# A Mamba-2 block and a mixture of experts on one core: head order, output weight on GpSimd, last chunk by hand, routing order

## Chip, cores and metric

One core of a Trainium2 chip runs the whole program: 2048 tokens of width 512 (four sequences of 512), in one launch. The metric is the device time in microseconds (us) from the start to the end of the program.

## The reference

The first layer is a Mamba-2 mixer with a residual, the second a routed mixture of experts with a shared expert and a residual. Cut to what matters here:

```python
# mixer: 64 heads of 16, state 128, chunks of 128 tokens
zxbcdt = layernorm(x) @ W_in + b_in            # z 1024 | xBC 1280 | dt 64
xBC = silu(depthwise_conv4(xBC) + conv_b)
dt = clip(softplus(dt + dt_bias), 1e-3, 1e-1);  a = -exp(A_log)
a_cum = cumsum(a * dt)                          # within a chunk
L = exp(a_cum[l] - a_cum[s]) for l >= s         # per head, 128 x 128
y = (C B^T * L) @ (x * dt) + exp(a_cum) * C @ state + D * x
y = rmsnorm(y * silu(z)) * norm_w
x2 = x + y @ W_out + b_out
# mixture: 32 experts in 4 groups, 2 groups kept, 4 experts chosen, capacity 128
h = layernorm(x2); scores = sigmoid(h @ gate_w.T); ...top groups, top 4, weights, slots...
out = x2 + sum_k w_k * expert_k(h) + shared_expert(h)
```

## The kernel before

The program has two stages with a barrier of all engines between them. `mamba_stage` works on 16 chunks of 128 tokens, four to a sequence. `moe_stage` does the routing (four batches of four chunks) and the shared expert of chunks 0 to 9 beside it, then 32 experts, then the rest of the shared expert and the sums.

No planner orders the work: each engine has a block (`@block.sync`, `gpsimd`, `scalar`, `vector`, `tensor`) in which a function `step(s)` calls the pieces of several chunks in a fixed order, and the engines meet in semaphores. A chunk n is spread over the steps n-2 to n+2. So `step(s)` of TensorE (line 1300) projects chunk s and s+1 while it does the diagonal blocks, states and output projection of chunk s-1. An engine works its list strictly in order: a wait holds all that stands behind it.

What the change and the prediction touch:

- **Parameters.** ScalarE's queue loads eight small rows (line 575 on). TensorE first turns `rows` and `drow` (lines 1106, 1108) and waits for VectorE's copy `cols` of them (`vset`, line 1109) before anything else, then turns the first normed chunk (`turn_xn`, 1119). `parameters()` on VectorE (991) prepares the convolution weights; in its middle it waits for three rows spread over all partitions (`heads_in`, 999). ScalarE waits for the same rows (586) before its list begins with the copy of `xnT` (607).
- **Step lengths.** `steplen` (775) makes `dts` and `adt` out of `edt`; `cumulate` (1180) is TensorE's running sum of them, `cumT` its transposed copy. The Sync engine (SP) writes `cumT` to DRAM (`cum_out`, 371) and reads it back 128 times over into the four 1 MB pieces of `L` (`cum_back`, 379). ScalarE turns a piece into differences (`differences`, 638, 16 rows in two halves) and takes their exponential (`decays`, 648); VectorE masks pieces 1 and 2 (833), GpSimd pieces 0 and 3 (536); TensorE multiplies them (`diagonal`, 1227).
- **Input weights.** SP loads the input weight in seven pieces into `win` (346), and `W_out` into `wout` (364, 2 MB). `norm_gains` (1019) multiplies the eight tiles of `wout` by `norm_w` on VectorE, inside `gate_y` of chunk 0; `params` tells TensorE's `project_out` (1272).
- **The gate.** `carried_y` (927) takes the carried part of y, GpSimd adds the skip (`add_skip`, 522), `add_diag` (941) adds the diagonal part, `gate_y` (951) multiplies with silu(z) (`silu_z`). ScalarE squares (706), VectorE sums (958), `mean_square` (979) and GpSimd's `rms_root` (528) make the scale, `out_rows` (988) the rows of x2, which SP stores.
- **The bridge.** Under the last chunk the kernel begins stage two: SP's `load_early` (434) brings back the first four chunks of x2, the gate weight, its bias and the shared gate weight; VectorE's `early_stats` (1025), GpSimd's `early_root` (539), TensorE's `early_gate` (1343) and `early_turns` (1327) work on them.
- **Routing.** In `moe_stage`, `turn_xn` (2027) turns a normed chunk, `logits` (2037) and `add_parts` (2047) make the gate's logits, `count` (2057) counts the chosen experts (`sel`, 1816), and `gate`, `up` (2074), `down` (2103) are the shared expert.

The order of the end of a step, as an example of how the lists read:

```python
            def step(s):
                ...
                cumulate(s + 1)
                diagonal(s - 1, 1)
                if s == CHUNKS:
                    early_gate()
                project_z(s + 1, 1)
                state(s - 1, 1)
                project_out(s - 1, 0)
```

## Time and profile before

| | us |
|---|---|
| median of 3 runs (lowest, highest) | 1002.37 (1000.65, 1002.87) |
| the profiled execution's own time | 1003.4 |
| its span in the profile | 1001.7 |
| TensorE busy (share of the span) | 947.4 (95%) |
| VectorE busy | 725.9 (72%) |
| ScalarE busy | 580.1 (58%) |
| GpSimd busy | 372.4 (37%) |
| barrier between the stages | near 601.7 |

PE is TensorE, DVE VectorE, ACT ScalarE, POOL GpSimd, and an engine name with a q its queue. All moments are counted from the span's start. An operation in a timeline row stands with its start, its length, and in brackets the idle time ahead of it and who ended that. Adjacent instructions of one kind are merged into a row with their count; on PE one matmul of the program with fp32 operands stands for two records.

### The profile page before, as it was taken

To read this page: it belongs to the slowest core of one execution; us is meant where nothing else is said; L and a number is where in the kernel's file an instruction comes from. 1 tells how busy PE (TensorE), PEld (TensorE's weight loads), DVE (VectorE), ACT (ScalarE), POOL (GpSimd) and SP (SyncE) were. 2 spreads that over 40 slices of the span, in tenths; PEclk is the share of its full clock that TensorE was granted. 3 is DMA by queue.
4 is the path that set the end of the run, shared out by engine and by line. 5 is a ranking of instruction groups with operands and counts; after the bars stand their busy time and mean duration, and the time that the engine had idled before them with its cause. 6 is when DMAs were issued, how large, how long until landed. Compare 5 with 4: busy or idle time off the path is not lost. (4 is left out here: it accounts for less than half of the span.)

```text
span 1001.7 us, 21618 instructions
## 1 busy us (share of the span) xinstructions
PE 947.4 (95%) x8058; PEld 772.7 (77%) x8058; DVE 725.9 (72%) x1899; ACT 580.1 (58%) x1490; POOL 372.4 (37%) x270
## 2 busy tenths in 40 slices
PE   4998999999999999999999769899999999999994
PEld 4986887788779878877887438677878888888882
DVE  5799999999999999999998656887222222222696
ACT  0598999998999999898999911111012222222000
POOL 2053465336525543663366520666601111111000
PEclk9899999999999999999999869999999999999997
DMA  9646646575675567455747709835289999963895
GB/s 310 249 162 184 208 153 203 202 232 174 203 224 177 203 206 224 157 179 221 235 141 231 244 11 355 315 115 192 71 301 349 361 340 364 355 213 142 303 358 190
DMA packets 91700, 226.75 MB, mean 226 GB/s; under 512 B 12739, under 2 KB 29199, under 8 KB 81099
## 3 DMA queue, kind: packets, MB, share of 16 engines
q1 hardware_dynamic: 83056, 211.66, 63.0%
q0 software_dynamic: 7680, 13.31, 3.5%
q8 instruction: 64, 1.05, 0.4%
q10 hardware_dynamic: 858, 0.40, 0.1%
q14 instruction: 42, 0.34, 0.1%
HBM read 174.81 MB, written 62.65 MB: 237 GB/s over the span
## 5 line engine op out<-in xcount | busy, mean ns | idle before, releaser
L638 ACT ACTIVATE L<-L,cum_s 128x128 f32<-128x128 f32 x1024 | 310.3, 393 | 14.8 <-DMA L<-cum_rows 14.8
L1139 PE MATMUL bank<-xnT,win 128*128 128x131 f32 (+1 forms) x2304 | 281.5, 280 | 0.0
L1139 PEld LDWEIGHTS bank<-xnT,win 128*128 128x128 f32 x2304 | 269.9, 194 | 8.9 <-issue 8.9
L536 POOL TENSOR_TENSOR L<-L,cbm 128x2048 f32<-128x2048 f32 x32 | 145.7, 4556 | 4.0 <-ACT L L648 3.9
L1272 PE MATMUL bank<-wout,y 128*128 128x512 f32 x256 | 120.4, 615 | 5.4 <-DVE y L951 5.4
L648 ACT ACTIVATE L<-L 128x2048 f32<-128x2048 f32 x64 | 121.8, 1903 | 0.0
L799 DVE SCALAR_TENSOR_TENSOR cvx<-bank,hw,cvx 128x128 f32<-128x128 f32 x384 | 112.5, 345 | 4.5
L1958 DVE SCALAR_TENSOR_TENSOR tg<-tg,bank 128x256 f32<-128x256 f32 x32 | 13.5, 422 | 136.5 <-ACT tg L1731 136.5
L513 POOL TENSOR_TENSOR dx<-cvx,cols 128x1024 f32<-128x1024 f32 x16 | 33.7, 2109 | 190.7 <-DVE cvx L890 190.7
L1653 POOL DMA_INDIRECT made_rows<-win,dest x32 | 31.1, 972 | 175.3 <-ACT win L1726 170.2
L1272 PEld LDWEIGHTS bank<-wout,y 128*128 128x128 f32 x256 | 48.7, 197 | 61.4 <-issue 53.2
L1227 PE MATMUL bank<-L,xd 128*32 128x128 f32 x2048 | 71.3, 281 | 11.2 <-DVE L L833 8.8
L2188 PEld LDWEIGHTS bank<-m_xnT,w1s 128*128 128x128 f32 x512 | 62.1, 192 | 15.8 <-issue 15.8
L833 DVE TENSOR_TENSOR L<-L,cbm 128x2048 f32<-128x2048 f32 x32 | 73.4, 2295 | 0.0
L1683 ACT ACTIVATE tg<-bank 128x512 f32<-128x512 f32 x16 | 9.5, 596 | 105.2 <-PE bank L2074 105.2
L1731 ACT ACTIVATE tg<-bank 128x256 f32<-128x256 f32 x32 | 12.3, 383 | 100.3 <-PE bank L2188 100.3
L1227 PEld LDWEIGHTS bank<-L,xd 128*32 128x32 f32 x2048 | 53.5, 111 | 20.9 <-DVE L L833 9.5
L2103 PE MATMUL bank<-sd,hT 128*128 128x512 f32 x128 | 60.9, 621 | 4.2 <-DVE hT L1874 3.8
L2188 PE MATMUL bank<-m_xnT,w1s 128*128 128x128 f32 x512 | 62.4, 275 | 0.8 <-ACT m_xnT L1719 0.8
L2188 PE MATMUL bank<-m_xnT,w3s 128*128 128x128 f32 x512 | 62.4, 275 | 0.0
L2197 PE MATMUL bank<-w2s,hT 128*128 128x512 f32 x128 | 60.2, 593 | 0.0
L2188 PEld LDWEIGHTS bank<-m_xnT,w3s 128*128 128x128 f32 x512 | 59.7, 192 | 0.0
(255 smaller groups left out, 1524.2 us busy)
## 6 DMA issues: line engine op xcount, KB each, us to landing
L<-cum_rows SPq DMA_DIRECT2D x64, 1024.0 KB, 5.6
made_rows<-zeros SPq DMA_DIRECT2D x16, 1024.0 KB, 6.3
w1s<-in_L_ffn_w SPq DMA_DIRECT2D x32, 512.0 KB, 4.7
w3s<-in_L_ffn_w SPq DMA_DIRECT2D x32, 512.0 KB, 6.5
w2s<-in_L_ffn_w SPq DMA_DIRECT2D x32, 512.0 KB, 7.4
w1s<-made_rows SPq DMA_DIRECT2D x16, 1024.0 KB, 8.5
slot_rows<-zeros SPq DMA_DIRECT2D x16, 520.0 KB, 7.2
win<-slot_rows SPq DMA_DIRECT2D x32, 260.0 KB, 5.6
```

What stands on the lines that cost most here:

```text
L513: nc.gpsimd.tensor_tensor(dx[:, :, :], cvx[:, n % 2, :, :], over_heads(cols[:, D0:D0 + KI], P), ALU.mult).then_inc(dx_rd, 1)
L536: nc.gpsimd.tensor_tensor(piece, piece, cbm[:, n % 2:n % 2 + 1, :].to_broadcast([P, PH, P]), ALU.mult).then_inc(m_rd[q], 1)
L638: ins = nc.scalar.activation(row, row, ACT.Relu, scale=-1.0, bias=cum_s[:, n % 2, q * PH + h:q * PH + h + 1])
L648: nc.scalar.activation(L[:, q, :, :], L[:, q, :, :], ACT.Exp, scale=-1.0).then_inc(l_rd[q], 1)
L799: ins = nc.vector.scalar_tensor_tensor(out=out[:, t, :], in0=tap(t, j), scalar=w, in1=out[:, t, :], op0=ALU.mult, op1=ALU.add)
L833: nc.vector.tensor_tensor(piece, piece, cbm[:, n % 2:n % 2 + 1, :].to_broadcast([P, PH, P]), ALU.mult).then_inc(m_rd[q], 1)
L1139: ins = nc.tensor.matmul(into[:, t * wide:(t + 1) * wide], win[:, k, c0 + t * P:c0 + (t + 1) * P], xnT[:, n % 2, k, HALO - halo:HALO + P], ...
L1227: ins = nc.tensor.matmul(into[g * STRIP:(g + 1) * STRIP, :], xd_flat[:, n % 2, at:at + STRIP], L[:, q, h % PH, :], start=(j == 0), stop=(j ...
L1272: ins = nc.tensor.matmul(bank[OUT][:, :], y[:, k, :], wout[:, k, :], start=(k == 0), stop=(k == KI - 1))
L2103: ins = nc.tensor.matmul(bank[down_bank(c)][:, :], hT[:, c % 2, f, :], sd[:, f, :], start=(f == 0), stop=(f == KS - 1))
L2188: ins = nc.tensor.matmul(bank[GUE[e % 2]][:, b + f * P:b + (f + 1) * P], w[:, e % NBUF, k, f * P:(f + 1) * P], xeT(e)[:, k, :], start=(k = ...
L2197: ins = nc.tensor.matmul(bank[DNE[e % 2]][:, :], hTe(e)[:, f, :], w2s[:, e % NBUF, f, :], start=(f == 0), stop=(f == KF - 1))
```

## The change

Head. SP loads the input weight in another order: x tiles 0 to 2, x tiles 6 and 7, B and C, then the rest. TensorE turns the first normed chunk before the parameter rows, and `vset` is waited for in `cumulate`. On VectorE `bdt` comes behind the convolution weights, and chunk 0's step length stands ahead of its first convolution. ScalarE's exponential of `A_log` comes behind its first copies. GpSimd scales `wout`, in step 0, as eight `tensor_tensor` of 128x512 in two halves with a count each.

Last chunk. SP brings the four x2 chunks between the first and second piece of the last `L`. VectorE does `early_stats` ahead of `sum_squares` of chunk 14, the differences of eight of the 16 rows of piece 1 by subtract and minimum with a tensor of zeros, their mask, and the skip's addition, in a list of its own (`last_chunk`); ScalarE and the later mask of piece 1 take the other eight rows. TensorE projects half 1 ahead of half 0 into bank 5 and sums the squares between them.

Routing. Two entries of ScalarE's list and four of TensorE's change places.

```diff
+LAST = CHUNKS - 1
+LAST_OUT = 5
...
@@ SP
             load_w(DT0, PROJ, wdt_in)
+            load_wx(0)
             load_wx(2)
-            load_wx(0)
+            load_w(B0, DT0, wbc_in)
             load_wz(1)
             load_x(1)
             load_wx(1)
-            load_w(B0, DT0, wbc_in)
             load_wz(0)
...
                 cum_back(s - 1, 0)
+                if s == CHUNKS:
+                    load_early_rows()
                 cum_back(s - 1, 1)
@@ GpSimd
+            def norm_gains(half):
+
+                wait(wout_in, 16)
+                wait(vset, 1)
+                for k in range(4 * half, 4 * half + 4):
+                    ins = nc.gpsimd.tensor_tensor(wout[:, k, :], wout[:, k, :],
+                                                  cols[:, 60 + k:61 + k].to_broadcast([P, HID]), ALU.mult)
+                ins.then_inc(params, 1)
...
-                if s == CHUNKS + 1:
+                if s == 0:
+                    norm_gains(0)
+                    norm_gains(1)
+                if s == CHUNKS:
                     early_root()
@@ ScalarE
+            def decay_rates():
+
+                wait(heads_in, 16 * 3)
+                nc.scalar.activation(neg_a[:, :], neg_a[:, :], ACT.Exp).then_inc(aset, 1)
...
+            def last_decays():
+
+                wait(last_seg, 1)
+                piece = L[:, 1, 0:PH // 2, :]
+                nc.scalar.activation(piece, piece, ACT.Exp).then_inc(last_l, 1)
@@ VectorE
+            def last_differences():
+
+                wait(zero_set, 1)
+                wait(cum_ld[1], 16 * CHUNKS)
+                wait(cums_rd, CHUNKS)
+                for h in range(PH // 2):
+                    row = L[:, 1, h, :]
+                    ins = nc.vector.scalar_tensor_tensor(out=row, in0=row, scalar=cum_s[:, LAST % 2, PH + h:PH + h + 1],
+                                                         in1=zeros[:, 0:P], op0=ALU.subtract, op1=ALU.min)
+                ins.then_inc(last_seg, 1)
...
+            def last_chunk():
+
+                n = LAST
+                last_differences()
+                out_rows(n - 1)
+                silu_z(n, 0)
+                last_masked()
+                carried_y(n, 1)
+                carried_y(n, 0)
+                last_skip(1)
+                last_skip(0)
+                masked(n, 1, PH // 2)
+                add_diag(n, 1)
+                gate_y(n, 1)
+                add_diag(n, 0)
+                gate_y(n, 0)
+
             def step(s):
                 convolve_bc(s)
                 add_state(s - 2, 1)
+                if s == CHUNKS:
+                    early_stats()
                 sum_squares(s - 2)
...
+                if s == -1:
+                    steplen(0)
                 convolve_x(s + 1, 0)
...
-                steplen(s + 1)
-                if s == CHUNKS:
-                    early_stats()
+                if s > -1:
+                    steplen(s + 1)
@@ TensorE
+                if s == CHUNKS:
+                    project_out(LAST, 1)
+                    sum_columns(LAST)
+                    project_out(LAST, 0)
+                    return
                 project_out(s - 1, 0)
...
             for s in range(-3, CHUNKS + 4):
                 step(s)
+                if s == -2:
+                    turn_parameters()
@@ moe_stage, ScalarE
             take_parts(1)
+            tanh_logits(1)
             take_xnT(8)
-            tanh_logits(1)
+            tanh_gate(3)
             take_xnT(9)
             take_xnT(10)
-            tanh_gate(3)
```

In the orders below a row is one kind of instruction on one engine, with its line, output and inputs, shape and count. First, TensorE at the program's start, before (L1106 and L1108 turn the parameters, L1119 the chunk, L1130 projects dt) and after (L1203 turns the chunk, L1192 and L1194 the parameters, L1214 projects dt).

```order
L1106 MATMUL bank<-ident,rows 128x76
L1108 MATMUL bank<-ident,drow 128x8
L1119 MATMUL bank<-ident,xn 128x128 x4
L1130 MATMUL bank<-win,xnT 128x64 x4
L1139 MATMUL bank<-xnT,win 128x131 x28
```

```order
L1203 MATMUL bank<-ident,xn 128x128 x4
L1192 MATMUL bank<-ident,rows 128x76
L1194 MATMUL bank<-ident,drow 128x8
L1214 MATMUL bank<-win,xnT 128x64 x4
L1223 MATMUL bank<-xnT,win 128x131 x28
```

The chunk is turned ahead of the parameters; the rest keeps its order. Second, VectorE in the last chunk, before, from the last rows of x2 of chunk 14 to the gate.

```order
L988 SCALAR_TENSOR_TENSOR x2o<-bank,rstd,xb 128x512
L927 TENSOR_TENSOR y<-bank,ecx 128x512 x2
L941 TENSOR_TENSOR y<-y,bank 128x512
L1029 BN_STATS stat<-win 128x6
...
L1034 MEMSET win 128x10x8
L833 TENSOR_TENSOR L<-L,cbm 128x2048
L871 SCALAR_TENSOR_TENSOR sz<-tz,sz 128x512
L951 TENSOR_TENSOR y<-y,sz 128x512
L941 TENSOR_TENSOR y<-y,bank 128x512
L951 TENSOR_TENSOR y<-y,sz 128x512
```

And the same place after.

```order
L883 SCALAR_TENSOR_TENSOR L<-L,cum_s,zeros 128x128 x8
L1052 SCALAR_TENSOR_TENSOR x2o<-bank,rstd,xb 128x512
L936 SCALAR_TENSOR_TENSOR sz<-tz,sz 128x512
L892 TENSOR_TENSOR L<-L,cbm 128x1024
L992 TENSOR_TENSOR y<-bank,ecx 128x512 x2
L899 TENSOR_TENSOR y<-y,dx 128x512 x2
L873 TENSOR_TENSOR L<-L,cbm 128x1024
L1006 TENSOR_TENSOR y<-y,bank 128x512
L1014 TENSOR_TENSOR y<-y,sz 128x512
L1006 TENSOR_TENSOR y<-y,bank 128x512
L1014 TENSOR_TENSOR y<-y,sz 128x512
```

The statistics (the rows of L1029, L1030 and L1034) have left this place for one ahead of the sum of squares of chunk 14; eight differences and two additions have come. Third, TensorE in the routing after `down(1)`, before.

```order
L2027 MATMUL bank<-ident,win 128x128 x4
L2047 MATMUL bank<-stack,w2s 128x32 x4
L2074 MATMUL bank<-m_xnT,su 128x128 x16
L2037 MATMUL bank<-m_xnT,win 32x128 x4
L2027 MATMUL bank<-ident,win 128x128 x4
L2037 MATMUL bank<-m_xnT,win 32x128 x4
L2027 MATMUL bank<-ident,w1s 128x128 x4
L2057 MATMUL bank<-sel,m_tri 128x32
...
L2074 MATMUL bank<-m_xnT,win 128x128 x16
```

And after (L2146 adds the parts, L2173 is up and gate, L2126 turns, L2136 logits, L2156 the count).

```order
L2146 MATMUL bank<-stack,w2s 128x32 x4
L2173 MATMUL bank<-m_xnT,su 128x128 x16
L2126 MATMUL bank<-ident,win 128x128 x4
L2173 MATMUL bank<-m_xnT,win 128x128 x16
L2136 MATMUL bank<-m_xnT,win 32x128 x4
L2126 MATMUL bank<-ident,win 128x128 x4
L2156 MATMUL bank<-sel,m_tri 128x32
```

The parts' sum stands ahead of turning chunk 8, and `gate(3)` ahead of the count of batch 1 instead of behind it.

## Rows read from the trace of the kernel before

**Rows 1.** The page: busy time, share of the span and instructions of TensorE.
```profile
PE 947.4 (95%) x8058; PEld 772.7 (77%) x8058; DVE 725.9 (72%) x1899; ACT 580.1 (58%) x1490; POOL 372.4 (37%) x270
```

**Rows 2.** Waits of TensorE, 0 to 130 us: total, times, longest wait.
```profile
PE bank L1272 <- DVE y L951: 3.2, 1, 3.2
```

**Rows 3.** Busy time by stretch: length, busy and count by engine, clock, DMA.
```profile
100.00:540.00 440.00, 440.00 (x4310) 360.69 (x4312) 418.98 (x1042) 408.40 (x1091) 212.71 (x116) 1.00 0.63 199
```

**Rows 4.** Timeline of TensorE, the head: start, length, line, operation.
```profile
15.20 8.57 PE L1139 MATMUL bank<-xnT,win 128*128 128x131 f32 x56
...
33.81 0.60 PE L1119 MATMUL bank<-ident,xn 128*128 128x128 f32 x4
...
55.87 0.66 PE L1119 MATMUL bank<-ident,xn 128*128 128x128 f32 x4 [1.94 <-DVE xn L766]
```

**Rows 5.** Timeline of VectorE, the head.
```profile
6.64 2.55 DVE L993 COPY drow<-dhead 8x128 f32<-8x128 f32 x1 [0.24 <-DMA dhead<-in_L_attn_D_param]
...
53.07 2.28 DVE L833 TENSOR_TENSOR L<-L,cbm 128x2048 f32<-128x2048 f32 x1
...
80.32 4.89 DVE L1022 TENSOR_SCALAR wout<-wout,cols 128x512 f32<-128x512 f32 x8
```

**Rows 6.** Timeline of ScalarE, the head.
```profile
37.51 2.44 ACT L638 ACTIVATE L<-L,cum_s 128x128 f32<-128x128 f32 x8 [1.44 <-DMA L<-cum_rows]
41.15 0.52 ACT L700 ACTIVATE thx<-cvx 128x384 f32<-128x384 f32 x1 [1.20 <-DVE cvx L805]
...
49.05 1.89 ACT L648 ACTIVATE L<-L 128x2048 f32<-128x2048 f32 x1
```

**Rows 7.** DMA issues of the first 60 us; then SP's timeline.
```profile
wout<-in_L_attn_W_out SPq DMA_DIRECT2D x1, 2048.0 KB, 18.7
...
7.86 5.68 SPq L364 DMA_DIRECT2D wout<-in_L_attn_W_out x1
28.09 0.52 SPq L371 DMA_DIRECT2D cum_rows<-cumT  x1
```

**Rows 8.** Timeline of GpSimd, the head.
```profile
6.46 2.66 POOL L486 MEMSET xd<- 128x3072 f32 x1 [0.64 <-DVE xn L766]
...
27.50 1.28 POOL L494 TENSOR_TENSOR xb<-x_in,bo 128x512 f32<-128x512 f32 x1
```

**Rows 9.** Timeline of TensorE, the last chunk.
```profile
583.18 1.93 PE L1227 MATMUL bank<-L,xd 128*32 128x128 f32 x32 [6.43 <-DVE L L833]
...
586.71 6.73 PE L1272 MATMUL bank<-wout,y 128*128 128x512 f32 x8 [0.99 <-DVE y L951]
...
593.42 3.68 PE L1272 MATMUL bank<-wout,y 128*128 128x512 f32 x8
```

**Rows 10.** Stretch of four us in that projection: busy time, granted clock, DMA.
```profile
588.00:592.00 4.00, 4.00 (x6) 1.42 (x6) 1.35 (x3) 0.00 (x0) 0.00 (x0) 0.50 0.02 4
```

**Rows 11.** Timeline of VectorE, the last chunk.
```profile
577.15 0.69 DVE L1029 BATCH_NORM_STATS2 stat<-win 128x6 f32<-128x512 f32 x1
...
580.89 2.23 DVE L833 TENSOR_TENSOR L<-L,cbm 128x2048 f32<-128x2048 f32 x1
```

**Rows 12.** Timeline of GpSimd, the last chunk.
```profile
566.15 9.05 POOL L536 TENSOR_TENSOR L<-L,cbm 128x2048 f32<-128x2048 f32 x2
...
580.97 2.21 POOL L542 TENSOR_TENSOR m_rstd<-m_mv,eps 128x4 f32<-128x4 f32 x1 [3.31 <-DVE m_mv L1030]
```

**Rows 13.** The last chunk's x2 loads (line L446), issue to landing.
```profile
DMA to landing us min/median/max: 4.5/4.9/5.0
```

**Rows 14.** Timeline of TensorE, the routing.
```profile
647.41 0.19 PE L2057 MATMUL bank<-sel,m_tri 128*128 128x32 bf16 x1 [2.06 <-DVE sel L1816]
...
647.75 5.30 PE L2074 MATMUL bank<-m_xnT,win 128*128 128x128 f32 x32
...
662.29 0.70 PE L2027 MATMUL bank<-ident,w1s 128*128 128x128 f32 x4
```

**Rows 15.** Timeline of VectorE, the routing: the normed row of chunk 12.
```profile
661.65 0.55 DVE L1768 TENSOR_SCALAR w1s<-w3s,m_mv,m_rstd 128x512 f32<-128x512 f32 x1 [2.17 <-POOL m_rstd L1618]
```

More of the change, by code:

```diff
@@ L516, in add_skip @@
             def add_skip(n, h):
-                if here(n) and carried(n):
+                if here(n) and carried(n) and n != LAST:
                     wait(off_ev[h], carries(n))
@@ L715, in step @@
                 take_xnT(s + 1)
+                if s == -1:
+                    decay_rates()
                 tanh_x(s, 0)
                 decays(s - 1, 0)
-                differences(s - 1, 1, 0)
+                if s == CHUNKS:
+                    last_decays()
+                else:
+                    differences(s - 1, 1, 0)
                 tanh_z(s, 1)
@@ L983, in out_rows @@
                 if here(n):
-                    wait(out_ps[1], n + 1)
+                    for h in range(2):
+                        wait(out_ps[h], n + 1)
                     wait(rstd2_rd, n + 1)
@@ L1014, in parameters @@
                 nc.vector.tensor_tensor(hb[:, :], hb[:, :], lead[:, HALO, :], ALU.add).then_inc(conv_set, 1)
+                dve.wait_ge(heads_in, 16 * 3)
+                own.then(nc.vector.tensor_tensor(bdt[:, :], bdt[:, :], poly[:, :], ALU.add))
                 dve.wait_ge(aset, 1)
@@ L1017, in parameters @@
                 dve.wait_ge(xd_zero, 2)
-            def norm_gains():
-                dve.wait_ge(wout_in, 16)
-                for k in range(KI):
-                    ins = nc.vector.tensor_scalar(wout[:, k, :], wout[:, k, :], cols[:, 60 + k:61 + k], None, ALU.mult)
-                ins.then_inc(params, 1)
             def early_stats():
-                wait(early_ld, 16 * 7)
+                wait(early_x, 16 * 4)
                 for c in range(BATCH):
@@ L1182, in cumulate @@
                 if here(n):
+                    wait(vset, 1)
                     wait(adt_rd, n + 1)
@@ L1266, in project_out @@
                     wait(y_rd[h], n + 1)
-                    wait(params, 1)
-                    if h == 0:
+                    wait(params, h + 1)
+                    begins, ends = (1, 0) if n == LAST else (0, 1)
+                    if n == LAST and h == begins:
+                        wait(xnT_rd, CHUNKS)
+                        wait(z_ev[0], CHUNKS)
+                        for g in range(2):
+                            wait(S_rd[g], keeps(n))
+                    elif h == begins:
                         diagonal_taken(n, 0)
                         wait(off_ev[0], carries(n))
+                    into = bank[LAST_OUT if n == LAST else OUT]
                     for k in range(4 * h, 4 * h + 4):
-                        ins = nc.tensor.matmul(bank[OUT][:, :], y[:, k, :], wout[:, k, :],
-                                               start=(k == 0), stop=(k == KI - 1))
+                        ins = nc.tensor.matmul(into[:, :], y[:, k, :], wout[:, k, :],
+                                               start=(h == begins and k == 4 * h), stop=(h == ends and k == 4 * h + 3))
                     ins.then_inc(out_ps[h], 1)
@@ L1343, in early_gate @@
             def early_gate():
-                wait(early_ld, 16 * 7)
+                wait(early_ld, 16 * 3)
                 for k in range(KH):
```

74 lines of the change are left out of this document (46 added, 28 removed).

## The prediction

> **What bounds the kernel now.** I read the page first: TensorE is busy for 947.4 of 1001.7 us [rows 1]. Then the busy time by stretch: from 100 to 540 us TensorE is busy for 440.00 of 440.00 us, while VectorE and ScalarE have 419 and 408 [rows 3]. So in the thirteen chunks or so in between only TensorE's own work counts, and a gain can only come from where it idles: the head, the last chunk, and the routing. Whatever TensorE gains in the head passes unchanged through the saturated stretch, and through the barrier if stage one ends earlier by as much.
>
> Then the timelines, place by place. In the head TensorE has no input before the parameters are through, and its second chunk is turned at 33.81, its third at 55.87 after a wait for VectorE [rows 4]. It waits 3.2 us for the first gated y [rows 2], because VectorE stands in 4.89 us of scaling the output weight just ahead of it [rows 5]. In the last chunk it waits 6.43 us for one mask and begins the output projection at 586.71 [rows 9]. In the routing it waits 2.06 us for a selection [rows 14].
>
> **A, the head: 6.0 us.** Nothing is added; the order changes. TensorE's turn of chunk 0 no longer waits for the parameters, and ScalarE copies it before it waits for `A_log`. What then holds dt's projection is the drow copy, ready near 9.2 (6.64 + 2.55) [rows 5], so TensorE reaches the 56 records that began at 15.20 [rows 4] near 11.3, 3.9 us earlier. Their weights: the new order puts 0.25 + 0.13 + 0.77 MB ahead of them. By the load that ends the queue (issued at 7.86, 18.7 us to landing, so 26.6, after 7.3 MB in all [rows 7]) that is about 8 us, in time. Then the step length stands ahead of the first convolution on VectorE, so `cumulate` finds its input, and TensorE turns chunk 1 near 25 to 26 instead of 33.81 [rows 4], some 8 us earlier.
>
> These 8 us can't all be kept. The rows of L need `cumT` through DRAM: written at 28.09 before [rows 7], with the queue empty, and first used by ScalarE at 37.51 [rows 6]. Now `cumT` is ready near 20.5, but the store stands in SP's queue behind the 2 MB of `wout` until 26.6. I take it that it lands 2.6 us earlier than before, and the first difference starts at 34.9. ScalarE also loses its 1.20 us wait for VectorE [rows 6], so the exponential of piece 2 (49.05 to 50.94) ends 3.8 us earlier, at 47.1. VectorE's mask of it began only at 53.07 [rows 5], since VectorE was late itself; VectorE is now 8 us early and begins at 47.1, that is 6.0 earlier. The turn of chunk 2 follows it: 55.87 becomes 49.9. From there TensorE is contiguous. Bounds: 3.3 us if the rows of L land no earlier at all (3.8 less 2.6, plus VectorE's 2.1 of slack), 8 if the small store overtakes `wout`.
>
> **B, the output weight: 3.2 us.** VectorE loses 4.89 us ahead of `gate_y(0, 0)` [rows 5]; TensorE waited 3.2 for it [rows 2], which goes, and then TensorE's own work is what is late. The eight operations on GpSimd cost 1.28 each by its nearest 128x512 row [rows 8], 10.2 in all, from 26.6 to 36.8; after its row of 27.50 GpSimd had nothing to do for some 20 us. Behind them stand `skip_gain(0)` and a norm root, not needed before 42. Hidden, as long as `wout` lands by about 32.
>
> Against B speaks what one pair of rows shows: the copy of 8x128 took 2.55 us beside a 2.66 us memset of GpSimd, and ended with it [rows 5, 8]. The Trainium skill, "SBUF — State Buffer", section "SBUF: two separate sides", says that the two engines' shared port pair is an exclusive lock, held for a whole instruction, and that a VectorE operation with two SBUF inputs takes it too; the trace agrees for this copy. What it would do is the third rival.
>
> **C, the last chunk: 6.3 us.** The end is set by TensorE's start of the output projection, 586.71 [rows 9]. I follow the new lists:
> - SP issues the four x2 loads near 552; 4.5 to 5.0 to landing when little else is on the way [rows 13], but now behind 1 MB of L: I take 560.5. VectorE's statistics (577.15 to 580.89, 3.7 us [rows 11]) run there until 564.2. Part of it fills a gap in which VectorE waited for ScalarE's squares, so chunk 14's sum, the mask of piece 2 and the rest move back by 2.8, an estimate.
> - GpSimd's early root, two operations of which the first took 2.21 us [rows 12], now stands ahead of its mask of piece 3. It ends near 567.7, and with chunk 14's root behind it the two masks, 566.15 to 575.2 before [rows 12], begin at 568.6 and end 2.4 later, at 577.6.
> - VectorE: eight differences 1.7 us, ending at 571.6; x2's row, silu and the first half mask until 574.1; the carried y and the skip until 576.5; the second half mask until 577.6. ScalarE has lost eight of its sixteen differences and ends ahead of that.
> - TensorE: piece 0 from 577.6, piece 1 to 579.7, the gate weight to 580.4, the projection at 580.4 instead of 586.71: 6.3 us.
>
> Gone is above all the 3.7 us of statistics behind the mask's input; late next is GpSimd's mask. The projection's first half took 6.73 us [rows 9] at a granted clock of 0.50, the lower of the two levels [rows 10], after TensorE's 6.43 us of idleness; the second took 3.68 [rows 9]. I keep that: there are still idle gaps ahead. Bounds of C: 4.5 if the rows land 2 us later, 9.4 if the clock does not fall (6.73 - 3.68 = 3.1 more).
>
> **D, the routing: 0.6 us.** TensorE no longer waits for the selection (2.06), and its `gate(3)` need not run in 5.30 [rows 14] at the low clock; by TensorE's list alone it would reach the turn of chunk 12 some 4 us before 662.29 [rows 14]. But that turn needs VectorE's row of 661.65, which waited for GpSimd's root behind four scatters [rows 15]. That chain starts from VectorE's choice of groups, which moves by only 0.6, as it now finds its logits ready. So TensorE waits 3 us there, and 0.6 is left. Bounds: 1.5 us worse than that if the clock falls in the new wait, as in `gate(3)`, which by the page's usual pace for 32 records would take 3.7, and 2 better if the chain is looser than I read it.
>
> **The sum.** 6.0 + 3.2 + 6.3 + 0.6 = 16.1 us off the profiled execution's 1003.4 gives 987.3. The median of the three runs is 1.0 below that execution, so against it the time is 986.3; I say 986.5.
>
> **The rivals.**
> 1. The head is bound by the rows of L entirely: the store waits for `wout`, the 1 MB of zeros is ahead of L in the queue as before, and L lands no earlier. For it: SP's own issue of `wout` took 5.68 us [rows 7]. Against: the queue was empty from 26.6 to 28.1. A is 3.3, the sum 13.4, time 989.2. Chance 0.18.
> 2. TensorE's clock stays up through the last chunk, as its longest wait is shorter than 6.43. C is 9.4, time 983.4. Chance 0.12.
> 3. GpSimd's scaling blocks VectorE by the shared port: 10.2 us of blocks lie over VectorE's first convolutions and silus. At most all 10.2 are lost, of which 2.0 are hidden, since VectorE waits for the exponential of piece 2 (47.1 less 53.07 - 8). Most of VectorE's operations there read PSUM, so I take a third, 3.4 less 2.0, time 987.9; the far end, 10.2 less 2.0, is 994.7. By the skill's rule read strictly the loss lies between these. Chance 0.10.
> 4. Slower than before: the statistics now stand in VectorE's list in front of everything of the last chunk. If the four loads land late, behind SP's waits or behind L, each us beyond 560.5 delays the end by one. At 576.6 the whole gain of 16.1 is gone, and beyond it the kernel is slower; a landing at 580 gives 986.5 + 19.5 = 1006. Against: 4.9 us to landing [rows 13]. Chance 0.03.
> 5. The change does not do what it says: it moves waits only, since each engine's work is unchanged in the saturated stretch, and TensorE loses in clock what it gains in idleness. A, C and D would have to vanish together. Time 1001 to 1003, chance 0.02.
>
> **How the numbers follow.** The forecast has 0.55, the rivals 0.18, 0.12, 0.10, 0.03 and 0.02. All low ends together (3.3 + 3.2 + 4.5 - 0.9 = 10.1) give 992.3, all high ends (8 + 3.2 + 9.4 + 2.6 = 23.2) 979.2. The low end of both at once is unlikely; the range is 981 to 993. A measurement of this kernel tells about 0.2% (2 us) from no change. Faster by more: all but rivals 4 and 5, 0.95. Within: 0.02. Slower: 0.03.
>
> **What would show it.** In the new profile: dt's projection near 9.5; the second chunk's turn near 25; ScalarE's first difference near 35, the third chunk's turn near 50 after a long wait; no wait of TensorE for the first gated y; the `wout` operations on GpSimd between 27 and 37; the last output projection some 15 us (A + B + C) earlier than 586.71; the barrier near 586; a wait of 3 us at the turn of chunk 12; the experts 16 us earlier. The prediction is wrong if the first difference of L starts after 37, if the statistics' wait ends after 563, or if the saturated stretch is no longer saturated.

## The result

The changed kernel takes 993.54 us (median of seven runs, 989.20 to 994.89) against 1000.63 (seven runs, 999.68 to 1002.87): a ratio of 0.9921, 95% interval 0.9901 to 0.9940. It is faster, by 7.1 us between the medians and 7.9 by the ratio. Timed once more, beside other kernels, it took 991.69 against 1002.02, ratio 0.9895 (0.9865 to 0.9924), 10.3 less. The forecast was 986.5 with a range of 981 to 993, worked out from a kernel before that had read 1002.37 in three runs, so it stood for a gain of 15.9 us. The sign was right, the first measurement lies 0.5 above the range, and a third to somewhat over half of that gain is missing. The profiled execution took 992.88 us, its span 991.2.

### The profile page after: what moved, and what is told of

The parts are those of the page before. It is cut to its first block and busy times, and to the rows that moved or that the text cites. A ratio compares the mean times of both kernels' runs of the same rounds, so it can differ in the third digit from the quotient of the medians.

```text
span 991.2 us, 21608 instructions
## 1 busy us (share of the span) xinstructions
PE 941.0 (95%) x8058; PEld 770.9 (78%) x8058; DVE 732.7 (74%) x1902; ACT 578.7 (58%) x1483; POOL 375.8 (38%) x276
## 5 line engine op out<-in xcount | busy, mean ns | idle before, releaser
L1364 PE MATMUL bank<-wout,y 128*128 128x512 f32 x256 | 117.1, 601 | 2.1 <-DVE y L1014 2.1
L1312 PE MATMUL bank<-L,xd 128*32 128x128 f32 x2048 | 70.4, 280 | 5.2 <-DVE L L873 3.2
L873 DVE TENSOR_TENSOR L<-L,cbm 128x2048 f32<-128x2048 f32 (+1 forms) x32 | 72.4, 2262 | 0.0
```

The costliest lines, as they stand in the source:

```text
L873: nc.vector.tensor_tensor(piece, piece, cbm[:, n % 2:n % 2 + 1, :].to_broadcast([P, PH - first, P]), ALU.mult).then_inc(m_rd[q], 1)
L1312: ins = nc.tensor.matmul(into[g * STRIP:(g + 1) * STRIP, :], xd_flat[:, n % 2, at:at + STRIP], L[:, q, h % PH, :], start=(j == 0), stop=(j ...
L1364: ins = nc.tensor.matmul(into[:, :], y[:, k, :], wout[:, k, :], start=(h == begins and k == 4 * h), stop=(h == ends and k == 4 * h + 3))
```

## The profile after

The page's busy times, to be held beside [rows 1]: TensorE is busy for 6.4 us less with the same number of records, which is time at the low clock, and VectorE for 6.8 us more. VectorE's new work (eight differences at 0.34 us and two skips at 0.68, some 4 us) is less than what it lost (4.89 us of scaling [rows 5]), so the 6.8 us have to be looked for.

```profile
PE 941.0 (95%) x8058; PEld 770.9 (78%) x8058; DVE 732.7 (74%) x1902; ACT 578.7 (58%) x1483; POOL 375.8 (38%) x276
```

**The head.** Timeline of TensorE (start, length, line, operation, and in brackets how long it sat idle before and for whom):

```profile
9.77 1.97 PE L1214 MATMUL bank<-win,xnT 128*128 128x64 f32 x8 [0.25 <-ACT xnT L631]
11.53 8.27 PE L1223 MATMUL bank<-xnT,win 128*128 128x131 f32 x56
...
24.43 0.60 PE L1203 MATMUL bank<-ident,xn 128*128 128x128 f32 x4
...
47.92 0.66 PE L1203 MATMUL bank<-ident,xn 128*128 128x128 f32 x4 [1.96 <-DVE xn L806]
50.54 1.93 PE L1312 MATMUL bank<-L,xd 128*32 128x128 f32 x32 [1.97 <-DVE xd L967]
52.41 4.74 PE L1223 MATMUL bank<-xnT,win 128*128 128x131 f32 x24
...
77.11 3.60 PE L1364 MATMUL bank<-wout,y 128*128 128x512 f32 x8
```

dt's projection, the 56 records, the turns of chunks 1 and 2 stand within 0.3 us of where the forecast had them (9.5, 11.3) or earlier (25 to 26, 49.9). Two things are new: a second wait at 50.54, and a slow group behind it (4.74 us where the same group took 3.72 before). The first gated y, for which TensorE waited 3.2 us [rows 2], is taken at 77.11 without a wait.

GpSimd's and VectorE's timelines under the scaling of the output weight:

```profile
27.97 8.03 POOL L562 TENSOR_TENSOR wout<-wout,cols 128x512 f32<-128x512 f32 x8 [6.04 <-DMA wout<-in_L_attn_W_out]
35.95 1.27 POOL L503 TENSOR_TENSOR xb<-x_in,bo 128x512 f32<-128x512 f32 x1
```
```profile
32.20 0.85 DVE L813 TENSOR_SCALAR dtm<-dtm 128x64 f32<-128x64 f32 x1
...
36.63 1.01 DVE L955 SCALAR_TENSOR_TENSOR cvx<-thx,cvx 128x384 f32<-128x384 f32 x1
...
45.11 2.29 DVE L873 TENSOR_TENSOR L<-L,cbm 128x2048 f32<-128x2048 f32 x1
47.32 0.54 DVE L806 TENSOR_SCALAR xn<-x_in,mv,rstd 128x512 f32<-128x512 f32 x1
```

The eight operations take 1.0 us each, and TensorE waits for none of them. But compare the lengths of VectorE's rows beside them: `dtm` of 128x64 took 0.85 us beside the scaling and takes 0.19 at the least, and the silu of 128x384 took 1.01 us beside the row that GpSimd does next and takes 0.55 elsewhere. VectorE then has no idle time ahead of its mask at 45.11, which it had been forecast to wait for.

**The last chunk.** When it begins, all is 8.8 us earlier: TensorE starts chunk 14's output projection at 549.59 instead of 558.42 (called P below; A and B together had been given 9.2). The timelines of TensorE, VectorE and GpSimd:

```profile
562.52 1.16 PE L1329 MATMUL bank<-ct,S 128*128 128x128 f32 x8
571.62 2.04 PE L1329 MATMUL bank<-ct,S 128*128 128x128 f32 x8 [7.94 <-DVE x2o L1052]
573.59 2.57 PE L1312 MATMUL bank<-L,xd 128*32 128x128 f32 x64
...
578.39 3.70 PE L1364 MATMUL bank<-wout,y 128*128 128x512 f32 x8
...
582.07 3.68 PE L1364 MATMUL bank<-wout,y 128*128 128x512 f32 x8
```
```profile
552.04 0.69 DVE L1088 BATCH_NORM_STATS2 stat<-win 128x6 f32<-128x512 f32 x1 [1.71 <-DMA win<-x_rows]
...
561.19 9.62 DVE L883 SCALAR_TENSOR_TENSOR L<-L,cum_s,zeros 128x128 f32<-128x128 f32 x8
570.73 0.74 DVE L1052 SCALAR_TENSOR_TENSOR x2o<-bank,rstd,xb 128x512 f32<-128x512 f32 x1
```
```profile
560.05 9.03 POOL L545 TENSOR_TENSOR L<-L,cbm 128x2048 f32<-128x2048 f32 x2
```

The row to stop at is 561.19: eight differences in 9.62 us. Taken by themselves they show what happened. Line L883, its shortest, median and longest instruction (ns):

```profile
L883 DVE SCALAR_TENSOR_TENSOR L<-L,cum_s,zeros x8: 337/339/4576, 561.2 to 570.5; 128x128 f32<-128x128 f32 x8
```

The usual one takes 0.34 us. The first ran from 561.19 to 564.73, the second 4.58 us to 569.23; GpSimd's two masks ended at 564.58 and at 569.08. Two instructions stood still, each until a mask of GpSimd was through, and the trace counts this as busy. That is most of VectorE's additional time on the page, and 7.9 us more than the 1.7 of the forecast: the x2 row behind them held TensorE's carried product for 7.94 us, and ScalarE's exponential came at 570.84.

The clock, by stretches of four us (busy time of PE, PEld, DVE, ACT and POOL, then the granted clock, DMA share and GB/s):

```profile
566.00:570.00 4.00, 0.00 (x0) 0.00 (x0) 4.00 (x5) 0.00 (x0) 3.08 (x1) 0.76 0.00 0
570.00:574.00 4.00, 2.38 (x16) 2.17 (x20) 4.00 (x9) 3.16 (x9) 0.00 (x0) 0.50 0.17 66
574.00:578.00 4.00, 3.37 (x98) 2.83 (x87) 3.90 (x6) 1.30 (x2) 0.00 (x0) 0.89 0.00 0
578.00:582.00 4.00, 4.00 (x14) 2.04 (x13) 2.83 (x6) 1.26 (x2) 0.00 (x0) 1.00 0.01 2
```

It was at the lower level (0.50, that is 1.2 GHz) from 570 to 574, after TensorE's idleness, and back at the upper one (2.4 GHz) when the output projection began at 578.39. The first half of the projection takes 3.70 us and not 6.73 [rows 9, 10].

**The routing.** TensorE, from the barrier on:

```profile
590.97 3.74 PE L2173 MATMUL bank<-first_xnT,win 128*128 128x128 f32 x32
...
601.75 0.88 PE L2126 MATMUL bank<-ident,win 128*128 128x128 f32 x4 [2.09 <-DVE win L1867]
602.42 1.75 PE L2146 MATMUL bank<-stack,w2s 128*128 128x32 f32 x8
603.99 6.22 PE L2173 MATMUL bank<-first_xnT,su 128*128 128x128 f32 x32
...
632.88 3.74 PE L2173 MATMUL bank<-m_xnT,win 128*128 128x128 f32 x32
...
652.05 0.74 PE L2126 MATMUL bank<-ident,w1s 128*128 128x128 f32 x4 [2.44 <-DVE w1s L1867]
652.63 5.36 PE L2173 MATMUL bank<-m_xnT,win 128*128 128x128 f32 x32
```

`gate(3)` takes 3.74 instead of 5.30 [rows 14] and the wait for the selection is gone, as forecast; the new wait at the turn of chunk 12 is there too (2.44; forecast 3), and behind it `gate(4)` takes 5.36. Not forecast is the opening: a wait of 2.09 and an up gate of 6.22 us. From the barrier (590.42) to the first count (614.65) it takes 24.23 us (20.76 before).

**The account of the 10.5 us** by which this execution's span is shorter: 8.83 up to P; 2.49 from P to the barrier (43.32 before, 40.83 now); -3.47 from the barrier to the first count; +0.76 from the first count to the fourth (71.12, 70.36); nothing from there to the last product (the same to 0.01 us); and 1.89 in that product, which waited 3.12 and took 5.40 (3.84 and 6.57 before).

## The experiments

Theory 1: VectorE's differences are stopped by GpSimd's masks, because each has two inputs in SBUF (its row of L and the zeros). Theory 2: L's rows were late, or the operation itself is slow. Theory 3: the held x2 row, and behind it TensorE's carried product, was what cost. A last rival puts the lost part into the clock. M is the start of GpSimd's two masks. The first four runs are of the last chunk, the next four undo one part each or move the head, the last four look at the routing and combine. All are edits of the changed kernel; "before" ran beside each group of four.

### Zeros in PSUM

```diff
+                wait(xd_rd[0], CHUNKS)
+                own.then(nc.vector.memset(bank[XT[0]][:, 0:P], 0.0))
...
-                      in1=zeros[:, 0:P], op0=ALU.subtract, op1=ALU.min)
+                      in1=bank[XT[0]][:, 0:P], op0=ALU.subtract, op1=ALU.min)
```

> The last chunk's eight differences on VectorE take their zeros from a cleared stretch of PSUM instead of SBUF, so that each has one SBUF input; nothing else changes. Times count from the start of GpSimd's two masks (M; 560.05 in the changed kernel, where the output projection began at M + 18.3). Theory 1, VectorE's operations with two SBUF inputs stand still while GpSimd's masks run: the eight differences take 1.7 us and not 9.6; the stop moves on to the next two-input operations (silu, the half mask), which then end by M + 10.4; the projection starts at M + 15.6, some 2.7 us earlier. Theory 2, the differences were late because of their rows of L (a landing) or because the operation itself is slow on VectorE: they still take 9 us or start late, and the projection stays at M + 18.3. Whole time: 991 by theory 1, 993.5 by theory 2, and up to 3 more in either if the clock is low in the projection.

Measured: 991.28 against 1002.75, ratio 0.9902 (0.9872 to 0.9932). VectorE's timeline:

```profile
560.84 2.16 DVE L885 SCALAR_TENSOR_TENSOR L<-L,cum_s,bank 128x128 f32<-128x128 f32 x8
562.91 0.75 DVE L1054 SCALAR_TENSOR_TENSOR x2o<-bank,rstd,xb 128x512 f32<-128x512 f32 x1
563.57 0.75 DVE L938 SCALAR_TENSOR_TENSOR sz<-tz,sz 128x512 f32<-128x512 f32 x1
564.25 5.54 DVE L894 TENSOR_TENSOR L<-L,cbm 128x1024 f32<-128x1024 f32 x1
569.71 1.28 DVE L994 TENSOR_TENSOR y<-bank,ecx 128x512 f32<-128x512 f32 x2
```

The same eight operations, beside the same masks (559.23 to 568.71), take 2.16 us once one input lies in PSUM. The silu behind them, with two SBUF inputs, slipped in where the first mask ended (0.75 us, 0.68 elsewhere). The stop moved on to the half mask (5.54 instead of 1.21), which met the second one. The projection starts at M + 16.6, 1.7 earlier than in the changed kernel (2.7 expected). Theory 2 is out.

### Differences back on ScalarE

```diff
-                if s == CHUNKS:
-                    last_decays()
-                else:
-                    differences(s - 1, 1, 0)
+                differences(s - 1, 1, 0)
...
-                last_differences()
                 out_rows(n - 1)
                 silu_z(n, 0)
-                last_masked()
...
-                masked(n, 1, PH // 2)
+                masked(n, 1)
```

> The last chunk's eight differences go back to ScalarE (16 instead of 8 there), VectorE masks piece 1 in one operation; everything else as changed. Theory 1 (the stop on VectorE is what cost): the swap itself was the loss. ScalarE ends its 16 differences and the exponential near M + 8; VectorE's silu and skip still stop for GpSimd's masks (to M + 9 and a little), then the whole mask takes 2.3 us; the projection starts at M + 15.2, 3 us earlier than in the changed kernel. Theory 2 (ScalarE would have been late anyway, so the swap cost nothing): the projection starts at M + 18.3 or later, and ScalarE's exponential ends after M + 11. Whole time 990.5 by theory 1, 993.5 or more by theory 2.

Measured: 991.04 against 1002.75, ratio 0.9884 (0.9862 to 0.9906). VectorE's timeline:

```profile
562.04 2.80 DVE L933 SCALAR_TENSOR_TENSOR sz<-tz,sz 128x512 f32<-128x512 f32 x1
564.76 1.27 DVE L989 TENSOR_TENSOR y<-bank,ecx 128x512 f32<-128x512 f32 x2
565.96 4.42 DVE L896 TENSOR_TENSOR y<-y,dx 128x512 f32<-128x512 f32 x2
```

ScalarE's exponential ended at M + 7.3. The silu and the two skips, with two SBUF inputs each, were the operations that stood still; the carried y between them, read from PSUM, did not. The projection started at M + 15.4, as expected. So the swap of the eight differences cost 3 us on the way to the projection, even though ScalarE was relieved by it. The whole times of these runs are too close to one another to tell that apart.

### The x2 row first

```diff
-                last_differences()
                 out_rows(n - 1)
+                last_differences()
```

> In the last chunk VectorE makes the x2 row of chunk 14 ahead of the eight differences instead of behind them. This row held TensorE's carried product for 7.94 us. Theory 1 (VectorE's own chain behind the stopped differences is the bound): TensorE's wait of 7.94 splits, its carried product runs some 8 us earlier, but the differences still end with GpSimd's second mask, and the projection starts at most 0.7 us earlier (M + 17.6 to M + 18.3). Theory 3 (the held carried product is what delayed the end): the projection starts 5 to 7 us earlier. Whole time 993 by theory 1, 987 by theory 3. If the clock falls in the longer wait that then stands just ahead of the projection, 3 us more.

Measured: 992.97 against 1002.75, ratio 0.9913 (0.9891 to 0.9935). The carried product ran at 562.36, and the differences still ended with GpSimd's second mask (562.19, 8.49 us). The projection started at M + 19.2, 0.9 later than in the changed kernel and not up to 0.7 earlier: TensorE's wait was now one of 8.80 directly ahead of the diagonals, which ran at the lower level (1.94 us for 32 records instead of 1.08). Theory 3 is out; the 7.94 us in the chain of TensorE were a symptom.

### The statistics beside the masks

```diff
-                if s == CHUNKS:
-                    early_stats()
                 sum_squares(s - 2)
...
                 out_rows(n - 1)
+                early_stats()
+                carried_y(n, 1)
+                carried_y(n, 0)
                 silu_z(n, 0)
                 last_masked()
-                carried_y(n, 1)
-                carried_y(n, 0)
...
-                if s == CHUNKS:
+                if s == CHUNKS + 1:
                     early_root()
```

> Zeros in PSUM as in the first run, and VectorE's statistics of the early rows (one SBUF input each) stand behind the x2 row, that is beside GpSimd's masks, instead of ahead of everything; GpSimd's early root stands behind its masks. Theory 1: GpSimd's masks begin 3.7 to 4.5 us earlier (no statistics and no root ahead), VectorE has only one-input work beside them (differences 1.7, x2 row, statistics 3.7, carried y 1.3) and none of it is stretched; silu and the masks follow when GpSimd is through. The projection starts 6 to 7 us earlier than in the changed kernel; whole time 987, or 990 if the projection runs at the low clock. Theory 2 (L's rows or the loads decide): the differences wait for their rows, and at most 2 us are gained.

Measured: 990.19 against 1002.75, ratio 0.9884 (0.9860 to 0.9908). Timelines of GpSimd and VectorE, then of TensorE:

```profile
557.36 9.06 POOL L545 TENSOR_TENSOR L<-L,cbm 128x2048 f32<-128x2048 f32 x2
```
```profile
558.96 2.16 DVE L885 SCALAR_TENSOR_TENSOR L<-L,cum_s,bank 128x128 f32<-128x128 f32 x8
561.03 0.75 DVE L1054 SCALAR_TENSOR_TENSOR x2o<-bank,rstd,xb 128x512 f32<-128x512 f32 x1
561.69 0.69 DVE L1090 BATCH_NORM_STATS2 stat<-win 128x6 f32<-128x512 f32 x1
...
565.44 1.22 DVE L994 TENSOR_TENSOR y<-bank,ecx 128x512 f32<-128x512 f32 x2
566.58 0.68 DVE L938 SCALAR_TENSOR_TENSOR sz<-tz,sz 128x512 f32<-128x512 f32 x1
567.18 1.22 DVE L894 TENSOR_TENSOR L<-L,cbm 128x1024 f32<-128x1024 f32 x1
```
```profile
573.27 4.79 PE L1365 MATMUL bank<-wout,y 128*128 128x512 f32 x8
```

No row of VectorE is stretched any more. From P to the projection it takes 23.4 us instead of 28.8, and to the barrier 36.5 instead of 40.8: of the 7 us by which the projection had missed its forecast 5.4 come back (6 to 7 expected), and 1.1 of these go again to the clock (4.79 instead of 3.70). The whole time, 0.9884 of the kernel before, is not told apart from the changed kernel's (0.9921 and 0.9895), as the intervals overlap.

### The output weight on VectorE again

```diff
-                if s == 0:
-                    norm_gains(0)
-                    norm_gains(1)
...
+                    if n == 0 and h == 0:
+                        norm_gains()
                     wait(sz_rd[h], n + 1)
```

> The output weight is scaled by VectorE again, in eight operations ahead of the first gated y; everything else as changed. If B is worth its forecast (3.2 us): TensorE waits 3 to 4 us for the first gated y near 80, the last chunk begins 3.2 us later, whole time 3.2 above the changed kernel (some 996.5). If GpSimd's scaling costs VectorE what it saves (the two engines stop one another): VectorE's stretched operations between 31 and 38 go back to their usual length (some 1.4 us in all), TensorE turns chunk 2 at 46.5 instead of 47.9, and the whole time is only 1.5 to 2 above.

Measured: 998.16 against 1001.86, ratio 0.9959 (0.9940 to 0.9978). TensorE's timeline:

```profile
49.77 1.69 PE L1309 MATMUL bank<-L,xd 128*32 128x128 f32 x32 [1.66 <-DVE xd L955]
51.39 3.98 PE L1220 MATMUL bank<-xnT,win 128*128 128x131 f32 x24
...
79.55 5.40 PE L1361 MATMUL bank<-wout,y 128*128 128x512 f32 x8 [4.05 <-DVE y L1004]
```

This splits the 9 us. Without B, TensorE turns chunk 3 at 90.12 (94.97 before, 85.89 with B): A alone is 4.9, B 4.2. The eleven profiles that have the head unchanged put that turn between 84.78 and 86.87, so B is 3.3 to 5.3. The wait for the first gated y is 4.05, and the projection behind it runs at a lower clock (5.40 instead of 3.60). B has a price as well, and it is the one that rival 3 named. Three stretched rows of VectorE between 31 and 38 us (the small sum of 128x9 with `lead` 0.47, `dtm` 0.85, silu 1.01) are back at 0.17, 0.20 and 0.55, 1.4 us in all. Up to 58.89 TensorE is 1.8 us ahead of the changed kernel (60.66; the other profiles with B are 0.7 to 2.8 behind), but only 0.5 of it at the turn of chunk 2, where 1.4 was expected. Most of the rest is in the slower group of 52.41.

### The old last chunk

The parts of the diff in the last chunk undone: `LAST = -1`, statistics, loads and root late, 16 differences on ScalarE, TensorE's and ScalarE's old orders.

> The last chunk as in the kernel before (ScalarE's differences, GpSimd's skip, statistics and loads of the early rows late, first half of the projection first); head, output weight and routing as changed. By the forecast C is worth 6.3 us: 1000. By the trace of the changed kernel it is worth 2.3: the projection started 0.7 us late against the shift of the head, and its first half ran 3 us shorter at the higher clock: 995.8. If the clock is all and it comes out low in both: 993.

Measured: 994.02 against 1001.86, ratio 0.9929 (0.9904 to 0.9953). From P to the projection 28.15 us, to the barrier 42.52; in the changed kernel's two profiles 28.8 and 29.4, to the barrier 40.8 and 41.4. So the new last chunk starts the projection 0.7 to 1.3 us later than the old, and has its 1.1 to 1.7 us of gain from its second half: the old one's first half took 5.51 us. By whole time C is not told apart from nothing.

### The old routing order

```diff
-            tanh_logits(1)
             take_xnT(8)
-            tanh_gate(3)
+            tanh_logits(1)
...
+            turn_xn(8)
             add_parts(1)
             up(2)
-            turn_xn(8)
-            gate(3)
             logits(8)
...
```

> The two swaps in the routing are undone; head, output weight and last chunk as changed. By the forecast D is worth 0.6 us (TensorE waits again for the selection, 2.06, but not at the turn of chunk 12): 994. Rival: the new wait at chunk 12 and the low clock behind it take all and more, D is a loss of 1.5: 992. Rival: as the gates run at 3.74 instead of 5.30, D is worth 2.4: 996.

Measured: 990.99 against 1001.86, ratio 0.9892 (0.9871 to 0.9913). From the first count to the fourth it takes 70.79 us, so undoing the order cost nothing there. The forecast's 994 for this run did not come; what D is worth is taken up below, from all profiles.

### The output weight loaded late

```diff
-            sp.dma_start(wout[:, :, :], ...).then_inc(wout_in, 16)
...
                 cum_back(s, 3)
+                if s == 0:
+                    sp.dma_start(wout[:, :, :], ...).then_inc(wout_in, 16)
```

> SP issues the 2 MB of the output weight behind the first store of cumT and the first two loads of L, and GpSimd scales it in two halves, behind the norm root of chunk 2 and behind its mask of chunk 0's piece 0; everything else as changed. If L's rows behind the output weight bound the head (rival 1 of the forecast): cumT's store lands near 23.5 instead of 27.9, ScalarE's first difference starts near 28.5 instead of 32.95, VectorE's mask of piece 2 near 43.7 (its own work, less the 1.4 us of stretching), the turn of chunk 2 near 46.3 and without the wait for the step behind it, 2.5 to 3.5 us earlier in all: 990.5. If VectorE's own work bounds it: 1 to 1.5 us, only what its operations were stretched by.

Measured: 992.83 against 1001.86, ratio 0.9913 (0.9890 to 0.9937): no gain. The loads of L went out at 24.17 instead of 28.15, and ScalarE's first difference began at 31.61, 1.3 us earlier and not 4.5, with 1 MB of zeros, 2 MB of L and 2 MB of weight under way together. VectorE:

```profile
44.91 2.28 DVE L875 TENSOR_TENSOR L<-L,cbm 128x2048 f32<-128x2048 f32 x1
47.11 1.26 DVE L808 TENSOR_SCALAR xn<-x_in,mv,rstd 128x512 f32<-128x512 f32 x1
```

Its mask came only 0.2 us earlier, from its own work, and its normed row was stretched (1.26 instead of 0.54) by GpSimd's scaling, which now stood at 44.89. TensorE turned chunk 2 at 48.43. So in the changed kernel the rows of L no longer bound the head; VectorE's own work does.

### The changed kernel again

> The changed kernel itself, as the standard for the three runs beside it. Theories on the clock: if the 3 us that the last chunk's projection gained by the high clock are real, the barrier to the first count of the routing takes as long as before (20.8 us), whole time 993. If they are only moved (the projection at the high clock is followed by a wait of 2 us and an up gate at the low clock in the routing's opening), barrier to first count takes over 23 us whenever the projection's first half takes 3.7, and 20.5 to 22.2 whenever it takes 4.4 or more.

Measured: 991.69 against 1002.02, ratio 0.9895. The projection's first half took 3.70, and still it was 20.68 us from the barrier to the first count: the second expectation is wrong as it was put. What the fourteen profiles do show: where the first gate behind the barrier took 3.74 (three of them, the changed kernel's first among these), a wait of 2.1 to 2.2 us for VectorE's normed row and an up gate of 5.0 to 6.6 us followed, and the first count came 22.6 to 24.4 us after the barrier; where that gate took 4.6 to 6.1 us, the up gate took 3.82, and the first count came after 20.5 to 22.2.

### The turn of chunk 12 behind the gate

```diff
-            turn_xn(12)
             gate(4)
+            turn_xn(12)
```

> In the changed kernel, TensorE's turn of chunk 12 in the routing stands behind gate(4) instead of ahead of it (and ScalarE's two copies likewise). Theory D1, TensorE's wait at that turn (2.44 us, and 3.3 in five of the other runs) and the low clock of gate(4) are what made the new routing order a loss: the wait is gone, gate(4) takes 3.74 and not 5.36, and from the first count to the fourth it takes 69 to 70 us instead of 70.4 to 73.4; whole time 1 to 2.5 below the changed kernel. Theory D2, the chain over VectorE's selection and GpSimd's root and scatters sets the pace, and TensorE only fills it: the wait comes back at the third count (for the selection), first to fourth count stay at 70.4 to 73.4, whole time the same.

Measured: 992.11 against 1002.02, ratio 0.9902 (0.9880 to 0.9923). The wait at chunk 12 is gone and `gate(4)` takes 3.82, but the third count waits 1.09 us for VectorE's selection, and first to fourth count take 70.81. It is theory D2: TensorE fills the time of a chain over VectorE's selection.

### The repaired last chunk with the other two routing orders

> The repaired last chunk (zeros in PSUM, statistics beside GpSimd's masks) with the routing's two swaps undone. If the new routing order costs 1 us on average, as first to fourth count read in ten profiles (71.1 and 70.8 with the old order, 70.4 to 73.4 and 72.1 on average with the new): 1 below the same kernel with the new order, some 987.5 to 989. If it gains the forecast 0.6: 990.

Measured: 986.77 against 1002.02, ratio 0.9855 (0.9828 to 0.9881); first to fourth count 71.12.

> The repaired last chunk with the turn of chunk 12 behind gate(4). By theory D1: 1 to 2.5 below the repaired last chunk alone, 986 to 988. By theory D2: the same as that, 988.5 to 990.

Measured: 987.21 against 1002.02, ratio 0.9854 (0.9827 to 0.9881); first to fourth count 72.02. These two are the best versions, 4.9 and 4.5 us below the changed kernel of the same group, and faster than both kernels by the medians; the interval of the changed kernel there (0.9865 to 0.9924) still overlaps theirs a little. The trace says the same without the noise of the end: their projections start 23.5 and 23.3 us after P, against 29.4. The second gives 3.0 of this back to the clock, as the first half of its projection took 6.72 us and not 3.70.

## Why the prediction was right or wrong

**A and B, 9.2 forecast, 8.8 to 9.1 measured: right in sum, with the mechanism only partly.** In the other ten profiles with the same head P lies between 548.20 and 550.27, that is 8.2 to 10.2 earlier than before. The places came as told (9.77, 11.53, 24.43). What was to hold the third chunk, ScalarE's exponential of piece 2, ended at 45.07 and VectorE's mask began at 45.11 out of its own work, 2 us earlier than forecast, as the rows of L were used at 32.95 and not 34.9. The 2 us went again into a wait that wasn't forecast (1.97 at 50.54, for `bt` and `ct`, whose tanh stands behind ScalarE's differences) and the slow group behind it. A alone was 4.9 (6.0 forecast), B 4.2 (3.2), and that the two errors cancel is luck. B was mis-sized low, as the wait of 3.2 [rows 2] grows to 4.05 when TensorE comes earlier, and brings a low clock. The eight operations took 1.0 us each and not the 1.28 of [rows 8].

**C, 6.3 forecast, 1.1 to 2.5 measured: the step that failed is "VectorE: eight differences 1.7 us, ending at 571.6".** Everything before it came as forecast, less the 9 us of shift: loads there at 552.0 (551.5), the masks from 560.05 to 569.08 (559.5 to 568.5). The differences ended at 570.8 where they were given 562.5, and the projection began 7 us late. The same part of the prediction has GpSimd's masks running from 568.6 to 577.6, and VectorE's differences, silu, half mask and skip under them: it laid operations with two SBUF inputs beside nine us of GpSimd work without a price. Rival 3 had the mechanism but put it at B alone, where VectorE's rows were stretched by 1.4 us. The mistake could have been seen: in the kernel before, everything that VectorE did from 566.15 to 575.2, beside the same two masks [rows 12], had a PSUM input (the scaled x, the x2 row, the carried y), and its silu and skip came after or stood on GpSimd. Elsewhere the kernel before shows the stop itself. Here are rows of VectorE, then of GpSimd, and the eight operations that scale the output weight:

```profile
309.83 1.06 DVE L805 TENSOR_TENSOR cvx<-cvx,lead 128x9 f32<-128x9 f32 x1
```
```profile
306.29 4.58 POOL L536 TENSOR_TENSOR L<-L,cbm 128x2048 f32<-128x2048 f32 x1
```
```profile
L1022 DVE TENSOR_SCALAR wout<-wout,cols x8: 473/475/2122, 80.3 to 84.7; 128x512 f32<-128x512 f32 x8
```

The small sum of 128x9, with two SBUF inputs, takes 0.17 us elsewhere; here it ended with GpSimd's mask. And 1.65 of the 4.89 us of scaling [rows 5], which the prediction read as VectorE's own work, are one instruction of 2.12 us (from 80.71) that ended 0.28 us after a product of GpSimd (80.62 to 82.55).

The Trainium skill, "SBUF — State Buffer", section "SBUF: two separate sides", says that a VectorE operation with two SBUF inputs and a GpSimd operation that reads SBUF exclude one another for a whole instruction. The runs agree: the same differences took 9.62 and 8.49 us and, with the zeros in PSUM, 2.16 us.

**The clock.** I kept the projection's first half at 6.73; it took 3.70, so 3.0 came back and C was 2.5 in this execution (from P to the barrier, 43.32 less 40.83). That was the gain of rival 2 with a wrong reason, and by luck: the clock did fall in the last chunk, and TensorE's longest wait was not shorter but longer (7.94), only it ended 6.8 us ahead of the projection, and by then the low stretch was over. In this profile the routing's opening took 3.5 again, by the wait and the slow up gate; in the second profile it did not. I can't say what decides it; it was not tried to set it.

**D, 0.6 forecast: not confirmed, the sign open.** The single steps came as told, with the new wait at chunk 12 between 0.78 and 3.33 us. First to fourth count take 70.4 to 73.4 us with the new order (nine profiles, mean 71.9) and 70.8, 71.1 and 71.1 with the old; the timed kernels lean to the old order (0.9892 against 0.9921 and 0.9895; 0.9855 against 0.9884), but those of a pair were mostly timed in different groups and their intervals overlap. The lower bound of the forecast, -0.9, is what the means give. The turn behind the gate shows why little can be had there: without the wait at chunk 12 TensorE waits for VectorE's selection at the third count.

**The end of the program** was no step of the prediction. TensorE's last product waits for VectorE, which waits for the rows `made_rows` to land. It waited 0.2 to 4.1 us and took 3.70 to 6.71 in the fourteen profiles, whatever was changed upstream; from 3.9 to 10.6 us together. Such a swing is as large as the terms of the sum, and runs of one kernel spread by up to 9 us here (988.56 to 997.28). In the kernel before the profiled execution was an unlucky one in this respect (10.4), and 1.9 of the 10.5 us between the two spans come from there.

## What to carry to other kernels

- Before work is laid beside a long GpSimd operation, sort VectorE's operations by where their inputs lie. Those with a PSUM input, and `bn_stats`, kept their length beside GpSimd's masks here; those with two SBUF inputs stood still until the mask in progress was through. Sometimes one operand can go to PSUM: a cleared stretch of a free bank was enough here.
- A stretched instruction is booked as busy, so look for groups whose mean is far from their median. A wait in the chain (7.94 us for the x2 row) may only be the shadow of it, as moving the row showed.
- When two waits of TensorE are removed one after the other, the clock moves as well. Price a wait together with the level at which the work behind it runs, and compare marks in the trace (here P, barrier, counts) and not only whole times.

## What was not expected of the hardware

- Around two masks of GpSimd issued back to back, only one of VectorE's instructions with two SBUF inputs came through between them: the first difference stood for the rest of mask 1, the second for all of mask 2 (4.58 us), and six ran at 0.34 us after it.
- GpSimd gives a little too: in the two runs in which VectorE's silu met the masks, the second mask took 4.97 us instead of 4.55.
- A VectorE operation with one SBUF input and an SBUF output can be held as well: `dtm` of 128x64 took 0.19 us at the least and 1.64 at the most, in both kernels; one of 1.41 us at 470.90 ended with GpSimd's mask (467.70 to 472.26). The page of the Trainium skill named above counts a VectorE operation in a two-port mode among those that take the shared port pair; whether this one ran in it no row shows.
- In the profiles of the two kernels a longer single wait left the projection faster than two shorter ones. In the changed kernel TensorE was idle from 563.7 to 571.6; the clock was at the lower level from about 568 to 575 (0.54 from 568 to 569 and from 574 to 575, 1.00 from 575 to 576). In the kernel before TensorE waited 1.96 us, then 6.43 [rows 9], with 1.5 us of work between; the lower level lasted from 576 to 592, through most of the projection's first half. No rule follows: with the wait directly ahead of the last diagonals (8.80 us, x2 row first) the first half took 4.47.
